# Layer-normalisation shifts computed on GpSimd, with a new order of the steady step, in a four-layer graph network kernel on one Trainium2 core

## Chip, cores and metric

The kernel runs on one core of a Trainium2 chip. The metric is the device time of one execution, in microseconds (us), and lower is better. Engines are named as the profile names them: PE is TensorE, DVE is VectorE, ACT is ScalarE, POOL is GpSimd, and SP is the engine that issues the transfers here. PEld is PE's weight load.

## What is computed

128 graphs of 128 nodes with 256 features pass through four layers. Each begins with a layer normalisation without scale and bias, and a ReLU:

```python
h = maximum(_layernorm(x), 0); x = x + L0(h, adj)   # three hops through a row-normalised exp(score) * adj
h = maximum(_layernorm(x), 0); x = x + L1(h, adj)   # two hypergraph convolutions with an inner layer norm
h = maximum(_layernorm(x), 0); x = x + L2(h, adj)   # a softmax weight for each node, times a value product
h = maximum(_layernorm(x), 0); x = x + L3(h, adj)   # adj @ h / degree, joined with h, times W
# _layernorm(x) = (x - mean) / sqrt(var + 1e-5)
```

The kernel computes the normalised value as `relu(x * rstd + shift)` with `shift = -mean * rstd`.

## The kernel before

The work is cut into 64 pairs of graphs (G = 2). A pair passes through the layers over several steps, as in a pipeline: step i works on pair i - lag, and each function gets its lag `k` (-3 for the first statistics, 3 for the last sum). `Step` (line 260) turns a lag into a semaphore count `s.n(k)` and a buffer slot, and `steps` (line 282) runs the steps -3 to 66. Every engine has its own hand-written list of functions for a step: PE at line 555, ACT at 774, DVE at 1094, POOL at 1216, SP at 315. The engines run their lists in order and meet only at semaphores, so an instruction that waits holds up all that stands behind it in its list. Nothing is planned at run time. In the middle of the run all lags are in work and every step is alike.

Matrix products are made exact by splitting both sides into a high and a low part, with three matmuls for each block (`product`; lines 341, 342 and 343 are its three matmuls). ACT copies a PSUM result to its high part (line 596), and DVE subtracts to get the low part (`rest`, line 808). All eight PSUM banks are in use and shared by products that follow one another.

The functions that matter here, with their lines:

- A normalisation. DVE `norm_stats` (852) runs two `bn_stats` (855) and two `bn_aggr` (860) for the mean and variance of layer 0 to 3. POOL `inverse_std` (1148) adds epsilon (1151) and raises to the power -0.5 (1156); for layer 3, `times_degree` (1159) multiplies by the degree (1163). DVE `norm_shift` (863, instruction at 869) makes the shift. ACT `norm` (621, instruction at 625) writes `normed`. PE transposes it (`turn_h0`, `turn_h2`, `turn_h3`, all line 375), or multiplies with it for layer 1 (`propagate`, 458).
- The transition matrix of layer 0. DVE makes `row_inv` (965), POOL `transition` (1190, instruction 1193) scales, PE `turn_t` (400) transposes, ACT copies `tT_hi`, DVE makes `tT_lo`, and PE `y1` uses them.
- The node sizes. PE `gram` (396), DVE `node_sizes` (909, instructions 912 to 917), ACT `gm_part` (661).
- Layer 1. PE `conv1` makes r, DVE `r_scaled` (997), ACT `r_relu` (712), PE `turn_r`, ACT `rT_part`, DVE `rT_rest`; one step later PE `conv2`, DVE `yp_whole` (1012), PE `propagate2` (493) and DVE `sum2` (1022), which writes x2.
- Layer 2. DVE `w_soft` (1060) and `sum3` (1068), whose two tensor inputs both lie in SBUF, write x3.
- Layer 3. ACT `zb_part` (762), DVE `zb_rest` (811), PE `output`. ACT `aT_part` and DVE `aT_rest` (921) split the transposed adjacency; `aT_rest` too has two SBUF inputs.
- POOL `residual1` (1196) makes `x1b` (1201) and `xh` (1205), two sums of 128x512.

```python
def norm_shift(s, k, layer):                     # DVE, before
    if s.on(k):
        ...
        dve.wait_ge(ready, s.n(k))
        dve.scalar_tensor_tensor(out=shift[layer][:], in0=moments[layer][:, :, 0], scalar=-1.0,
                                 in1=scale[:], op0=ALU.mult, op1=ALU.mult)
```

Of the kernel before, what the change touches and what calls it, by code (L numbers as in the profile page):

```python
# [24 lines left out]
ALU = mybir.AluOpType  # L25
# [11 lines left out]
def build_program(nc, pairs, wk_in, wv0_in, cols_in, w1_in, w2_in, wqkv_in, w3_in, bk_in, b1_in, b2_in, out):  # L37
    G, N, D = 2, 128, 256
# [8 lines left out]
    with ExitStack() as ctx:  # L47
# [59 lines left out]
        moments = [sb(f"moments{n}", [N, G, 2]) for n in range(4)]  # L107
        var_eps = [sb(f"var_eps{n}", [N, G]) for n in range(4)]
        shift = [sb(f"shift{n}", [N, G]) for n in range(4)]
        rstd = [sb(f"rstd{n}", [N, G]) for n in range(4)]  # L110
# [69 lines left out]
        def wide(b):  # L180
# [32 lines left out]
        stored = sem("stored")  # L213
        stats_done, moments_done, var_done, rstd_done, shift_done, normed_done = (
            [sem(f"{name}_done{n}") for n in range(4)]
            for name in ("stats", "moments", "var", "rstd", "shift", "normed"))
        r_mean_done = [sem(f"r_mean_done{g}") for g in range(G)]
# [115 lines left out]
        def _(pe):  # L333
# [221 lines left out]
            def step(s):  # L555
                qkv(s, 2, 1)
                y2(s, -1, 0)
                y2(s, -1, 1)
                output(s, 3, 1)
                mean_k(s, 2, 0)  # L560
                mean_k(s, 2, 1)
                score_rows(s, -1)
                propagate(s, 0, 0)
                propagate(s, 0, 1)
                weight_rows(s, 2)
                conv2(s, 1, 0)
                gram(s, -1)
                conv2(s, 1, 1)
                conv1(s, 0, 0)
                propagate2(s, 1, 0)  # L570
                turn_t(s, -1)
                propagate2(s, 1, 1)
                conv1(s, 0, 1)
                turn_r(s, 0, 0)
                y1(s, -1, 0)
                turn_h3(s, 2)
                y1(s, -1, 1)
                turn_r(s, 0, 1)
                turn_h0(s, -2)
                zb(s, 2, 0)  # L580
                zb(s, 2, 1)
                turn_h2(s, 1)
                y0(s, -1, 0)
                y0(s, -1, 1)
                qkv(s, 1, 0)
                output(s, 2, 0)

            prepare_l0()
            pe.wait_ge(consts, 8)
            steps(pe, step, {1: prepare_l1})  # L590


        @block.scalar
        def _(act):
# [179 lines left out]
            def step(s):  # L774
                qkv_part(s, 2)
                norm1(s, 0)
                y2_part(s, -1)
                out_relu(s, 3)
                leaky_scores(s, -1)
                ph_part(s, 0)  # L780
                score_exp(s, -1)
                weight_exp(s, 2)
                norm0(s, -2)
                gm_part(s, -1)
                tT_part(s, -1)
                r_relu(s, 0, 0)
                norm3(s, 2)
                r_relu(s, 0, 1)
                h3T_part(s, 2)
                rT_part(s, 0, 0)  # L790
                y1_part(s, -1)
                norm2(s, 1)
                rT_part(s, 0, 1)
                aT_part(s, 1)
                h2T_part(s, 1)
                zb_part(s, 2)
                r_squares(s, 0)
                h0T_part(s, -2)

# [5 lines left out]
        def _(dve):  # L805
# [45 lines left out]

            def norm_stats(layer, src, count):
# [10 lines left out]
            def norm_shift(s, k, layer):  # L863

                if s.on(k):
                    scale, ready = (rstd_deg, rstd_deg_done) if layer == 3 else (rstd[layer], rstd_done[layer])
                    dve.wait_ge(moments_done[layer], s.n(k))
                    dve.wait_ge(ready, s.n(k))
                    dve.scalar_tensor_tensor(out=shift[layer][:], in0=moments[layer][:, :, 0], scalar=-1.0,  # L869
                                             in1=scale[:], op0=ALU.mult, op1=ALU.mult)\  # L870
                       .then_inc(shift_done[layer], 1)


            def stats0(s, k):
                if s.on(k):
                    x4_slot = s.slot(k, SLOTS)
                    dve.wait_ge(pair_loaded[x4_slot], s.loads(k))
                    norm_stats(0, x_in[:, x4_slot], s.n(k))

# [102 lines left out]
            def stats1(s, k):  # L982
                if s.on(k):
                    dve.wait_ge(x1_done, s.n(k))
                    norm_stats(1, x1, s.n(k))

# [42 lines left out]
            def stats2(s, k):  # L1029
                if s.on(k):  # L1030
                    dve.wait_ge(x2_done, s.n(k))
                    norm_stats(2, x2[:, s.slot(k, 2)], s.n(k))

# [59 lines left out]

            def step(s):
                stats1(s, 0)
                h0T_rest(s, -1)
                incidence(s, -1)
                norm_shift(s, -2, 0)
                norm_shift(s, 0, 1)
                edge_sizes(s, -1)  # L1100
                scores(s, -1)
                stats0(s, -3)
                weights(s, 2)
                degrees(s, 2)
                y2_rest(s, -1)
# [5 lines left out]
                node_sizes(s, -1)  # L1111
                sum3(s, 2)
                yp_whole(s, 1)
                stats3(s, 2)
                r_scaled(s, 0, 0)
                tT_rest(s, -1)
                sum2(s, 1)
                norm_shift(s, 2, 3)
                r_scaled(s, 0, 1)
                stats2(s, 1)  # L1120
                h3T_rest(s, 2)
                norm_shift(s, 1, 2)
                rT_rest(s, 0, 0)
                y1_rest(s, -1)
                rT_rest(s, 0, 1)
                aT_rest(s, 1)
                h2T_rest(s, 1)
                zb_rest(s, 2)
                sum1(s, -1)
# [5 lines left out]
        def _(pool):  # L1135
# [5 lines left out]
            pool.memset(ident[:], 0.0).then_inc(consts, 1)  # L1141
            pool.wait_ge(consts, 6)
            pool.affine_select(out=ident[:], in_=ident[:], compare_op=ALU.not_equal, fill=1.0, base=0,
                               pattern=[[-1, N]], channel_multiplier=1).then_inc(consts, 2)
            pool.wait_ge(consts, 8)
            pool.memset(qk_sb[:], 1.0).then_inc(zeroed, 1)

            def inverse_std(s, k, layer):
                if s.on(k):
                    pool.wait_ge(moments_done[layer], s.n(k))  # L1150
                    pool.tensor_tensor(var_eps[layer][:], moments[layer][:, :, 1], eps_ln[:], ALU.add)\  # L1151
                        .then_inc(var_done[layer], 1)
                    pool.wait_ge(var_done[layer], s.n(k))
                    if s.past(k + 1):
                        pool.wait_ge(normed_done[layer], s.n(k + 1))
                    pool.tensor_tensor(rstd[layer][:], var_eps[layer][:], minus_half[:], ALU.pow)\  # L1156
                        .then_inc(rstd_done[layer], 1)

            def times_degree(s, k):
# [55 lines left out]

            def step(s):
                r_inverse_std(s, 1)
                inverse_std(s, 0, 1)
                scaled_incidence(s, -1)
                sum4(s, 3)  # L1220
                transition(s, -1)
                inverse_std(s, 2, 3)
                times_degree(s, 2)
                r_mean(s, 0, 1)
                inverse_std(s, 1, 2)
                residual1(s, 0)
                r_mean(s, 0, 0)
                inverse_std(s, -3, 0)

# [60 lines left out]
```

## Time and profile before

| what | value |
|---|---|
| median of 3 runs | 1589.91 us (1589.58 to 1591.74) |
| the profiled execution | 1591.46 us, of which the span from its first to its last instruction is 1589.7 us |
| granted TensorE clock, mean | 0.986 |
| busy: PE, DVE, ACT, POOL | 1510.3, 1276.4, 1068.8, 637.1 us |
| instructions | 33271 |
| read from and written to HBM | 45.49 MB and 16.78 MB, mean 39 GB/s |

The busy times are sums over all steps. Matmuls overlap in the records (a 128x256 matmul is recorded with 0.28 us and the next one starts 0.12 us later), so PE's share overstates what the array does. PE's time is therefore read from start to start.

### The profile page before, as it was taken

The page shows a single profiled execution, that of the slowest core. Times are in us where ns is not written, and L with a number is a line of the kernel's source. Part 1 is how long each engine was busy: PE and PEld are TensorE (multiplying, and loading weights), DVE is VectorE, ACT ScalarE, POOL GpSimd, SP SyncE. Part 2 cuts the span into 40 slices and gives each one's busy share as a digit, 9 for nine tenths or more (in the row PEclk, how much of TensorE's full clock was granted, in tenths as well). Part 3 has the DMA queues.
Part 4 walks back from the last instruction along what each step waited for, and adds up shares of the span by engine and source line. Part 5 has one row for each costly group of instructions (what it writes and reads, how often), then busy time and mean ns, then how long its engine had stood idle before and what let it go on. Part 6 is the DMA issues. An engine that isn't in the chain of part 4 may idle for free.

```text
span 1589.7 us, 33271 instructions
## 1 busy us (share of the span) xinstructions
PE 1510.3 (95%) x11164; PEld 1420.1 (89%) x11164; DVE 1276.4 (80%) x4431; ACT 1068.8 (67%) x2695; POOL 637.1 (40%) x1164
## 2 busy tenths in 40 slices
PE   3699999999999999999999999999999999999984
PEld 3689999999999999999999999999999999999974
DVE  3578888888888888888888888888888888888862
ACT  2467677676777767767677676776776767777652
POOL 1234344344444434434434443443443444444331
PEclk9899999999999999999999999999999999999996
DMA  3110110111111011011011101101101111110000
GB/s 142 34 34 31 48 41 31 47 48 35 37 48 41 31 48 41 31 48 46 27 46 48 41 31 48 41 32 47 41 32 47 48 36 36 48 41 21 21 14 14
DMA packets 29257, 64.40 MB, mean 41 GB/s; under 512 B 3360, under 2 KB 11808, under 8 KB 29088
## 3 DMA queue, kind: packets, MB, share of 16 engines
q1 hardware_dynamic: 29088, 62.28, 11.6%
q8 instruction: 90, 1.47, 0.4%
q14 instruction: 79, 0.65, 0.1%
HBM read 45.49 MB, written 16.78 MB: 39 GB/s over the span
## 4 chain that ended last, share of the span: by engine, by line
PE 62%; DVE 23%; issue 7%; ACT 6%; DMA 0%; POOL 0%; POOLq 0%; SPq 0%; ACTq 0%; DVEq 0%
PE psum L341 14%; PE psum L342 14%; PE psum L343 14%; PE psum L375 6%; PE psum L493 4%; DVE shift L869 4%; PE psum L458 4%; ACT normed L625 3%; DVE yp L1012 3%; DVE ph_lo L808 3%; ACT h3T_hi L596 2%; DVE w_soft L1060 2%; DVE x L1068 2%; DVE w_nmax L1052 2%; DVE alpha L953 2%
## 5 line engine op out<-in xcount | busy, mean ns | idle before, releaser
L341 PE MATMUL psum<-wk_hi,h0T_hi 128*128 128x256 f32 (+1 forms) x768 | 229.4, 299 | 15.7 <-DVE h0T_lo L808 14.8
L342 PE MATMUL psum<-wk_lo,h0T_hi 128*128 128x256 f32 (+1 forms) x768 | 218.9, 285 | 0.0
L343 PE MATMUL psum<-wk_hi,h0T_lo 128*128 128x256 f32 (+1 forms) x768 | 218.6, 285 | 0.0
L1156 POOL TENSOR_TENSOR rstd<-var_eps,minus_half 128x2 f32<-128x2 f32 x256 | 177.6, 694 | 20.0
L625 ACT ACTIVATE normed<-x,shift,rstd 128x256 f32<-128x256 f32 x256 | 139.8, 597 | 50.2 <-DVE shift L869 50.2
L341 PEld LDWEIGHTS psum<-wk_hi,h0T_hi 128*128 128x128 f32 x768 | 146.8, 191 | 17.4 <-DVE h0T_lo L808 16.1
L1151 POOL TENSOR_TENSOR var_eps<-moments,eps_ln 128x2 f32<-128x2 f32 x256 | 50.4, 197 | 266.7 <-DVE moments L860 266.7
L341 PE MATMUL psum<-w_hi,h3T_hi 128*128 128x256 f32 x512 | 150.7, 294 | 5.5 <-DVE h3T_lo L808 3.6
L1213 POOL TENSOR_TENSOR x<-x_relu,x 128x512 f32<-128x512 f32 x64 | 82.0, 1282 | 182.2 <-ACT x_relu L770 182.2
L341 PE MATMUL psum<-w_hi,rT_hi 128*128 128x256 f32 x512 | 155.0, 303 | 0.0
L375 PE MATMUL psum<-ident,normed 128*128 128x128 f32 x768 | 121.1, 281 | 28.8 <-ACT normed L625 28.7
L343 PEld LDWEIGHTS psum<-wk_hi,h0T_lo 128*128 128x128 f32 x768 | 147.5, 192 | 0.0
L342 PEld LDWEIGHTS psum<-wk_lo,h0T_hi 128*128 128x128 f32 x768 | 146.6, 191 | 0.0
L855 DVE BATCH_NORM_STATS2 stats<-x 128x6 f32<-128x256 f32 x384 | 143.4, 416 | 2.2
L342 PE MATMUL psum<-w_lo,rT_hi 128*128 128x256 f32 x512 | 144.8, 283 | 0.0
L343 PE MATMUL psum<-w_hi,rT_lo 128*128 128x256 f32 x512 | 144.7, 283 | 0.0
L342 PE MATMUL psum<-w_lo,h3T_hi 128*128 128x256 f32 x512 | 144.5, 282 | 0.0
L343 PE MATMUL psum<-w_hi,h3T_lo 128*128 128x256 f32 x512 | 144.3, 282 | 0.0
L596 ACT ACTIVATE qk_sb<-psum 128x256 f32<-128x256 f32 x64 | 24.7, 386 | 150.5 <-PE psum L343 150.5
L375 PEld LDWEIGHTS psum<-ident,normed 128*128 128x128 f32 x768 | 87.7, 142 | 42.4 <-ACT normed L625 36.2
L808 DVE TENSOR_TENSOR rT_lo<-psum,rT_hi 128x512 fp32r<-128x512 f32 x128 | 87.6, 685 | 33.6 <-ACT rT_hi L596 33.6
L596 ACT ACTIVATE tT_hi<-psum 128x256 fp32r<-128x256 f32 x64 | 24.5, 383 | 132.9 <-PE psum L404 132.9
(153 smaller groups left out, 5318.3 us busy)
## 6 DMA issues: line engine op xcount, KB each, us to landing
pair_in<-in_pairs SPq DMA_DIRECT2D x64, 512.0 KB, 3.6
out_x<-x SPq DMA_DIRECT2D x64, 256.0 KB, 2.0
aT_late<-in_pairs SPq DMA_DIRECT2D x64, 128.0 KB, 3.5
x<-in_w SPq DMA_DIRECT2D x2, 512.0 KB, 9.2
wk_f<-in_wk SPq DMA_DIRECT2D x1, 770.0 KB, 6.8
w_f<-in_w SPq DMA_DIRECT2D x1, 512.0 KB, 8.6
v_sb<-in_wqkv SPq DMA_DIRECT2D x1, 384.0 KB, 9.6
wv<-in_wv SPq DMA_DIRECT2D x1, 256.0 KB, 3.7
```

What stands on the lines that cost most here:

```text
L341: pe.matmul(dst, lh, rh, start=first, stop=False)
L342: pe.matmul(dst, lh, rl, start=False, stop=False)
L343: last = pe.matmul(dst, ll, rh, start=False, stop=n == len(terms) - 1)
L375: last = pe.transpose(dst[:, n * N:(n + 1) * N], src[:, n], ident[:])
L458: last = pe.matmul(ph_ps[:, n * N:(n + 1) * N], h1[:, g, c * N:(c + 1) * N], gm[:, s.slot(k, SLOTS), g], start=True, stop=True)
L493: last = pe.matmul(conv_ps[:, g], gm[:, s.slot(k, SLOTS), g], yp[:, g], start=True, stop=True)
L596: return nc.scalar.activation(dst, src, func)
L625: last = nc.scalar.activation(normed[layer][:, g], src[:, g], ACT.Relu, bias=shift[layer][:, g:g + 1], scale=scale[:, g:g + 1])
L808: return dve.tensor_tensor(dst, src, hi.bitcast(F32), ALU.subtract)
L855: last = dve.bn_stats(stats[layer][:, g], src[:, g])
L1156: pool.tensor_tensor(rstd[layer][:], var_eps[layer][:], minus_half[:], ALU.pow)\
L1213: pool.tensor_tensor(x4[:], x4_relu[:], x3[:, s.slot(k, 2)], ALU.add)\
```

## The change

The DVE function `norm_shift` is taken out. POOL turns the sign of the mean between epsilon and the power, and multiplies behind the power, so that the shift of each layer is made in POOL's queue. The sign is turned behind the wait for the previous pair's `normed`, which stood after the epsilon sum before too. DVE's `norm_stats` now waits for the previous pair's shift ahead of `bn_aggr`. PE's `turn_h3` gets a wait on x2. The lists of a step are in a new order on PE, ACT, DVE and POOL; SP's is the same.

```diff
 # POOL
+            pool.memset(minus_one[:], -1.0).then_inc(consts, 1)
 def inverse_std(s, k, layer):
     pool.wait_ge(moments_done[layer], s.n(k))
     pool.tensor_tensor(var_eps[layer][:], moments[layer][:, :, 1], eps_ln[:], ALU.add)
-    pool.wait_ge(var_done[layer], s.n(k))
     if s.past(k + 1):
         pool.wait_ge(normed_done[layer], s.n(k + 1))
+    pool.tensor_tensor(mean_neg[layer][:], moments[layer][:, :, 0], minus_one[:], ALU.mult)
+    pool.wait_ge(var_done[layer], s.n(k))
     pool.tensor_tensor(rstd[layer][:], var_eps[layer][:], minus_half[:], ALU.pow)
+    if layer != 3:
+        norm_shift(s, k, layer, rstd[layer], rstd_done[layer])
+def norm_shift(s, k, layer, scale, ready):
+    pool.wait_ge(ready, s.n(k))
+    pool.wait_ge(mean_neg_done[layer], s.n(k))
+    pool.tensor_tensor(shift[layer][:], mean_neg[layer][:], scale[:], ALU.mult)
 def times_degree(s, k):
     ...
+    norm_shift(s, k, 3, rstd_deg[:, :, 0], rstd_deg_done)
 # DVE
-def norm_shift(s, k, layer): ...
 def norm_stats(s, k, layer, src):
     ...
+    if s.past(k + 1):
+        dve.wait_ge(shift_done[layer], s.n(k + 1))
 # PE
 def turn_h3(s, k):
     pe.wait_ge(normed_done[3], s.n(k))
+    pe.wait_ge(x2_done, s.n(1))
```

The lists of a step, before and after (g is written behind the lag, the functions of unchanged place at the head are "..."):

```
PE before:   ... weight_rows, conv2(1,0), gram, conv2(1,1), conv1(0,0), propagate2(1,0), turn_t, propagate2(1,1),
             conv1(0,1), turn_r(0,0), y1(-1,0), turn_h3, y1(-1,1), turn_r(0,1), turn_h0, zb(2,0), zb(2,1),
             turn_h2, y0(-1,0), y0(-1,1), qkv(1,0), output(2,0)
PE after:    ... weight_rows, conv2(1,0), conv2(1,1), gram, turn_h0, conv1(0,0), turn_t, propagate2(1,0),
             propagate2(1,1), conv1(0,1), y1(-1,0), turn_h3, y1(-1,1), turn_r(0,0), turn_r(0,1), zb(2,0), zb(2,1),
             y0(-1,0), turn_h2, y0(-1,1), output(2,0), qkv(1,0)
ACT before:  ... norm0, gm_part, tT_part, r_relu(0), norm3, r_relu(1), h3T_part, rT_part(0), y1_part, norm2,
             rT_part(1), aT_part, h2T_part, zb_part, r_squares, h0T_part
ACT after:   ... norm0, aT_part, gm_part, tT_part, norm3, r_relu(0), h3T_part, r_relu(1), y1_part, rT_part(0), norm2,
             rT_part(1), zb_part, h2T_part, h0T_part, r_squares
DVE before:  stats1, h0T_rest, incidence, norm_shift 0, norm_shift 1, edge_sizes, scores, stats0, weights, degrees,
             y2_rest, weight_max, ph_rest, alphas, row_sums, softmax, node_sizes, sum3, yp_whole, stats3, r_scaled(0),
             tT_rest, sum2, norm_shift 3, r_scaled(1), stats2, h3T_rest, norm_shift 2, rT_rest(0), y1_rest,
             rT_rest(1), aT_rest, h2T_rest, zb_rest, sum1
DVE after:   h0T_rest, stats1, incidence, stats0, scores, edge_sizes, weights, y2_rest, degrees,
             weight_max, ph_rest, alphas, row_sums, softmax, sum3, yp_whole, stats3, node_sizes, r_scaled(0),
             tT_rest, sum2, r_scaled(1), stats2, h3T_rest, y1_rest, rT_rest(0), aT_rest, rT_rest(1),
             zb_rest, h2T_rest, sum1
POOL before: r_inverse_std, inverse_std 1, scaled_incidence, sum4, transition, inverse_std 3, times_degree,
             r_mean(1), inverse_std 2, residual1, r_mean(0), inverse_std 0
POOL after:  inverse_std 1, r_inverse_std, scaled_incidence, sum4, inverse_std 0, transition, inverse_std 3,
             times_degree, inverse_std 2, r_mean(0), residual1, r_mean(1)
```

## Rows read from the trace of the kernel before

**Rows 1.** The page: busy times, and the granted clock in 40 slices.

```profile
PE 1510.3 (95%) x11164; PEld 1420.1 (89%) x11164; DVE 1276.4 (80%) x4431; ACT 1068.8 (67%) x2695; POOL 637.1 (40%) x1164
...
PEclk9899999999999999999999999999999999999996
```

**Rows 2.** DVE's timeline, a step's maximum (start, us): steps 3 and 62 of it.

```profile
120.44 0.43 DVE L1052 TENSOR_REDUCE w_nmax<-psum 128x2 f32<-128x256 f32 x1
...
1503.03 0.42 DVE L1052 TENSOR_REDUCE w_nmax<-psum 128x2 f32<-128x256 f32 x1
```

**Rows 3.** The waits: us in total, times, longest.

```profile
PEld psum L375 <- ACT normed L625: 36.2, 66, 7.1
...
PEld psum L493 <- DVE yp L1012: 32.5, 62, 1.2
```

**Rows 4.** PE's timeline of one steady step: the first stop.

```profile
827.75 0.40 PE L343 MATMUL psum<-w_hi,ph_lo 128*128 128x512 f32 x1
828.22 0.70 PE L493 MATMUL psum<-yp,gm 128*128 128x256 f32 x2
```

**Rows 5.** PE's timeline of the same step: the second stop.

```profile
835.97 0.27 PE L343 MATMUL psum<-w_hi,h3T_lo 128*128 128x256 f32 x1
836.42 0.66 PE L375 MATMUL psum<-ident,normed 128*128 128x128 f32 x4 [0.17 <-ACT normed L625]
836.83 0.36 PE L338 MATMUL psum<-bk_r,ones_r 128*128 128x256 f32 x1
```

**Rows 6.** PE's timeline: the start of qkv(2,1), and of conv2(1,0) in that step.

```profile
841.42 0.34 PE L341 MATMUL psum<-wqkv_hi,h2T_hi 128*128 128x384 f32 x1
...
846.62 0.36 PE L341 MATMUL psum<-w_hi,rT_hi 128*128 128x256 f32 x1
```

**Rows 7.** DVE's timeline, the same step.

```profile
825.49 0.61 DVE L1060 TENSOR_TENSOR w_soft<-w_exp,w_inv 128x2 f32<-128x2 f32 x1
...
827.29 0.87 DVE L1012 SCALAR_TENSOR_TENSOR yp<-psum,r_rstd,bw_all 128x256 f32<-128x256 f32 x2
828.08 0.74 DVE L855 BATCH_NORM_STATS2 stats<-x 128x6 f32<-128x256 f32 x2
...
834.19 0.99 DVE L869 SCALAR_TENSOR_TENSOR shift<-moments,rstd 128x2 f32<-128x2 f32 x1
```

**Rows 8.** POOL's timeline, the same step.

```profile
825.47 0.61 POOL L1193 TENSOR_TENSOR trans<-alpha,row_inv 128x256 f32<-128x256 f32 x1 [1.53 <-DVE row_inv L965]
...
829.46 0.70 POOL L1156 TENSOR_TENSOR rstd<-var_eps,minus_half 128x2 f32<-128x2 f32 x1
...
833.87 1.29 POOL L1201 TENSOR_TENSOR x1b<-x,b_rows 128x512 f32<-128x512 f32 x1
```

**Rows 9.** Two tiles, shift and w_soft: duration in ns, least, median and most.

```profile
L869 DVE SCALAR_TENSOR_TENSOR shift<-moments,rstd x192: 148/153/1136, 16.4 to 1555.4; 128x2 f32<-128x2 f32 x192
...
L1060 DVE TENSOR_TENSOR w_soft<-w_exp,w_inv x64: 160/614/614, 99.1 to 1568.5; 128x2 f32<-128x2 f32 x64
```

**Rows 10.** ACT's timeline of the same step.

```profile
825.10 1.09 ACT L625 ACTIVATE normed<-pair_in,shift,rstd 128x256 f32<-128x256 f32 x2
...
832.95 0.60 ACT L596 ACTIVATE h3T_hi<-psum 128x512 fp32r<-128x512 f32 x1 [0.21 <-PE psum L375]
```

**Rows 11.** Groups by form: busy us, mean ns of one.

```profile
L1205 POOL TENSOR_TENSOR xh<-x1b,normed 128x512 f32<-128x512 f32 x64 | 82.7, 1293 | 5.0
...
L1068 DVE SCALAR_TENSOR_TENSOR x<-v_sb,w_soft,x 128x256 f32<-128x256 f32 x128 | 56.3, 482 | 0.1
L811 DVE SCALAR_TENSOR_TENSOR zb_lo<-psum,deg_inv,zb_hi 128x256 fp32r<-128x256 f32 x128 | 56.1, 480 | 3.9 <-ACT zb_hi L762 3.9
...
L808 DVE TENSOR_TENSOR aT_lo<-aT_late,aT_hi 128x256 fp32r<-128x256 f32 x64 | 26.6, 415 | 1.5 <-ACT aT_hi L596 1.5
```

**Rows 12.** The first steps: ACT's first norm, and POOL's first transition.

```profile
16.61 1.09 ACT L625 ACTIVATE normed<-pair_in,shift,rstd 128x256 f32<-128x256 f32 x2 [1.90 <-DVE shift L869]
...
29.61 0.61 POOL L1193 TENSOR_TENSOR trans<-alpha,row_inv 128x256 f32<-128x256 f32 x1 [4.13 <-ACT normed L625]
```

More of the change, by code:

```diff
@@ L108, in build_program @@
         var_eps = [sb(f"var_eps{n}", [N, G]) for n in range(4)]
+        mean_neg = [sb(f"mean_neg{n}", [N, G]) for n in range(4)]
+        minus_one = sb("minus_one", [N, G])
         shift = [sb(f"shift{n}", [N, G]) for n in range(4)]
@@ L213, in build_program @@
         stored = sem("stored")
-        stats_done, moments_done, var_done, rstd_done, shift_done, normed_done = (
+        stats_done, moments_done, mean_neg_done, var_done, rstd_done, shift_done, normed_done = (
             [sem(f"{name}_done{n}") for n in range(4)]
-            for name in ("stats", "moments", "var", "rstd", "shift", "normed"))
+            for name in ("stats", "moments", "mean_neg", "var", "rstd", "shift", "normed"))
         r_mean_done = [sem(f"r_mean_done{g}") for g in range(G)]
@@ L566, in step @@
                 conv2(s, 1, 0)
+                conv2(s, 1, 1)
                 gram(s, -1)
-                conv2(s, 1, 1)
+                turn_h0(s, -2)
                 conv1(s, 0, 0)
+                turn_t(s, -1)
                 propagate2(s, 1, 0)
-                turn_t(s, -1)
                 propagate2(s, 1, 1)
                 conv1(s, 0, 1)
-                turn_r(s, 0, 0)
                 y1(s, -1, 0)
@@ L577, in step @@
                 y1(s, -1, 1)
+                turn_r(s, 0, 0)
                 turn_r(s, 0, 1)
-                turn_h0(s, -2)
                 zb(s, 2, 0)
                 zb(s, 2, 1)
+                y0(s, -1, 0)
                 turn_h2(s, 1)
-                y0(s, -1, 0)
                 y0(s, -1, 1)
+                output(s, 2, 0)
                 qkv(s, 1, 0)
-                output(s, 2, 0)
             prepare_l0()
-            pe.wait_ge(consts, 8)
+            pe.wait_ge(consts, 9)
             steps(pe, step, {1: prepare_l1})
@@ L850, in prepare_l1, with norm_stats @@
                 rest(w3_lo[:], w3_f, w3_hi[:]).then_inc(weights_done, 1)
-            def norm_stats(layer, src, count):
+            def norm_stats(s, k, layer, src):
+                count = s.n(k)
                 for g in range(G):
@@ L861, in norm_stats @@
                 last.then_inc(moments_done[layer], 1)
[L863 to L871, printed above, removed]
             def stats0(s, k):
@@ L1110, in step @@
                 softmax(s, 2)
-                node_sizes(s, -1)
                 sum3(s, 2)
@@ L1114, in step @@
                 stats3(s, 2)
+                node_sizes(s, -1)
                 r_scaled(s, 0, 0)
@@ L1121, in step @@
                 h3T_rest(s, 2)
-                norm_shift(s, 1, 2)
+                y1_rest(s, -1)
                 rT_rest(s, 0, 0)
-                y1_rest(s, -1)
+                aT_rest(s, 1)
                 rT_rest(s, 0, 1)
-                aT_rest(s, 1)
+                zb_rest(s, 2)
                 h2T_rest(s, 1)
-                zb_rest(s, 2)
                 sum1(s, -1)
@@ L1152, in inverse_std @@
                         .then_inc(var_done[layer], 1)
-                    pool.wait_ge(var_done[layer], s.n(k))
                     if s.past(k + 1):
                         pool.wait_ge(normed_done[layer], s.n(k + 1))
+                    pool.tensor_tensor(mean_neg[layer][:], moments[layer][:, :, 0], minus_one[:], ALU.mult)\
+                        .then_inc(mean_neg_done[layer], 1)
+                    pool.wait_ge(var_done[layer], s.n(k))
                     pool.tensor_tensor(rstd[layer][:], var_eps[layer][:], minus_half[:], ALU.pow)\
                         .then_inc(rstd_done[layer], 1)
+                    if layer != 3:
[3 more added lines that the diff above has]
+                pool.wait_ge(mean_neg_done[layer], s.n(k))
+                pool.tensor_tensor(shift[layer][:], mean_neg[layer][:], scale[:], ALU.mult)\
+                    .then_inc(shift_done[layer], 1)
             def times_degree(s, k):
@@ L1216, in step @@
             def step(s):
+                inverse_std(s, 0, 1)
                 r_inverse_std(s, 1)
-                inverse_std(s, 0, 1)
                 scaled_incidence(s, -1)
                 sum4(s, 3)
+                inverse_std(s, -3, 0)
                 transition(s, -1)
@@ L1223, in step @@
                 times_degree(s, 2)
+                inverse_std(s, 1, 2)
+                r_mean(s, 0, 0)
+                residual1(s, 0)
                 r_mean(s, 0, 1)
[L1225 to L1228, printed above, removed]
             steps(pool, step, {})
```

35 lines of the change are left out of this document (16 added, 19 removed).

## The prediction, made before the changed kernel ran

> **What bounds the kernel now.** The page comes first. PE is busy for 95% of the span; DVE, ACT and POOL have room, and the granted clock is near full speed but for the ends [rows 1]. So the questions are how long PE needs for a step, and where it stops in one. A step is read from DVE's maximum, which comes once in each: from step 3 to step 62, (1503.03 - 120.44) / 59 = 23.43 us [rows 2]. These steps, the one before and the one behind them make about 61 of this kind; the rest fill and drain the pipeline.
>
> The waits name two repeated stops of PE: a weight load waited 62 times for DVE's yp and 66 times for ACT's normed [rows 3]. The timeline gives their size. **First stop**: the last matmul of conv1(0,0) starts at 827.75 and needs 0.23 of issue (its neighbours stand that far apart), yet propagate2 starts at 828.22 and not at 827.98, a loss of 0.24; the restart costs some 0.09 more [rows 4]. I take 0.33. **Second stop**: the last matmul of zb starts at 835.97, so turn_h2 could start at 836.09. It starts at 836.42, and the matmul behind it comes 0.41 later where the same four transposes take 0.35 elsewhere [rows 5]. I take 0.39. Without both, a step is 23.43 - 0.72 = 22.71 us of matmuls that follow one another. That is the floor, since the change leaves every matmul as it is.
>
> The first stop is the place of yp in DVE's list: it starts at 827.29, behind w_soft, node_sizes and sum3 [rows 7]. The second is layer 2's normalisation. DVE's shift for it stands behind h3T_rest and then lasts 0.99, where this product alone takes 0.15 [rows 7, 9]. It ends at 835.18, when POOL's x1b ends (833.87 + 1.29) [rows 8]. w_soft shows the same: 0.61 beside POOL's trans (both end at about 826.1), but 0.16 at its shortest [rows 7 to 9]. So a DVE instruction with two SBUF inputs stands still until a POOL instruction that reads SBUF is done.
>
> **The change, part by part.** I walk through the new lists with T = 0 at the start of qkv(2,1), 841.42 or one step (23.43) earlier, 817.99 [rows 2, 6]. PE's lengths are from start to start on its timeline of this one step, of which rows 4 to 6 are pieces (0.12 for a matmul of 256 columns, 0.18 for 384, 0.23 for 512, 0.11 for a transpose): conv2(1,0) begins at 5.20 [rows 6], both conv2 and gram take 3.39 together, turn_h0 0.44, conv1(g) 1.40, turn_t 0.22, propagate2 0.88, y1(g) 1.07, turn_h3 and turn_h2 0.44 each, turn_r(g) 0.44, zb 1.41, y0(g) 1.19, output 1.05, qkv(1,0) 1.06. PSUM results reach ACT or DVE 0.2 behind the last issue.
>
> 1. *yp.* Up to w_soft DVE does what it did. The transition now comes later on POOL (point 3), so w_soft takes 0.16 and not 0.61; node_sizes (0.48) is moved behind stats3. sum3 starts at 7.7 and not 8.5, and yp is done at 9.4. PE wants it at 10.65, since propagate2 now stands behind turn_h0 and conv1. Stop one goes: **-0.33**.
> 2. *Node sizes.* They end at 10.8; gm follows on ACT at 10.9, tT_hi at 11.2, tT_lo is done at 12.0. y1(-1,0) has moved behind conv1(0,1), to 12.9. ACT waits 2.5 us ahead of gm, in the idle time that it had ahead of tT_hi. Cost 0.
> 3. *Layer 0.* POOL's inverse_std 0 now stands ahead of transition and waits for this step's normed, done at 826.19, T = 8.2 [rows 10]. Then come mean_neg (0.2; sum3 may hold it until 8.6, a piece of it takes 0.48 [rows 11]), the power (0.70), the shift (0.2) and trans (0.61): trans is done at 10.3, where before it ended at 8.1 [rows 8]. turn_t has been moved to 10.4. Cost 0, with 0.1 to spare, the tightest place on POOL.
> 4. *Layer 3.* moments at 10.3, then 0.2 + 0.15 + 0.7 + 0.2 + 0.2 and 0.08 for each wait: the shift is ready at 12.0, normed at 13.1, and turn_h3 comes at 14.0. x2, on which it now waits as well, is done at 12.8. Cost 0.
> 5. *Layer 1's r.* h3T_part now goes ahead of r_relu(1). turn_h3 ends at 14.45, ACT's copy starts at 14.65 and goes on for 0.49, r_relu(1) with its accumulator takes 0.75: r is ready at 15.9. turn_r(0,1) wants it at 15.95. A tie: **+0.05**, between 0 and 0.15.
> 6. *Layer 2.* stats2 ends at 14.8 as before. POOL's shift is ready at 16.2 without standing in DVE's queue or behind x1b, and normed follows rT_part at 18.0. turn_h2 comes at 19.0, behind y0(-1,0). Stop two goes: **-0.39**.
> 7. *aT_rest.* It has two SBUF inputs. Before, it ran when POOL was done with its large sums, in 0.42 [rows 11]. Now rT_rest(0) ends at 17.7, and POOL's xh starts at 17.6 and lasts 1.29 [rows 11]. If xh is first, aT_rest is held until 18.9, rT_rest(1) and zb_rest (0.8) follow, and zb_lo is done at 20.75 where output(2,0) comes at 20.6: a stop of 0.2 with the restart. If aT_rest is first, zb_lo is done at 20.25. **+0.12** as the middle of 0 and 0.25.
> 8. *The turn of the step.* y0 ends at 20.6, sum1 at 21.6, h0T_lo at 22.2, and y2 comes at 23.8. stats1 behind it is done at T = 0.5 of the next step; with 0.2 + 0.15 + 0.7 + 0.2 on POOL the shift is ready at 1.9, where ACT begins norm1 as it did before (2.0). Cost 0. qkv(1,0) has its h2T_lo 0.7 early.
> 9. *New instructions.* A sign product and a shift on POOL four times a step, 8 x 0.2 = 1.6 us, less the four shifts that DVE loses. POOL is busy for 40% [rows 1]; no row shows mean_neg itself, and var_eps of the same size takes 0.20, so 0.15 to 0.3. DVE's new wait for the previous pair's shift was fulfilled a step earlier: 0. No transfer is moved; stats0 reads a pair 1.9 us earlier in the step, a pair asked for a whole step before: 0.
>
> On the two blocked rows [rows 7, 8] the Trainium skill agrees: SBUF — State Buffer, Who interferes with whom, says that a VectorE instruction with two SBUF inputs contends with a GpSimd instruction that reads SBUF, and that the one issued second is fully blocked. By it point 7 is decided by 0.1 us of order, and could be 0.25. Against the change speaks GPSIMD Engine Reference, Engine selection, which sends elementwise work to VectorE, as GpSimd is about half as fast with two inputs; as an estimate of that page each moved product would be 0.3, trans 0.1 later, and the sum -0.50.
>
> Sum: -0.33 - 0.39 + 0.05 + 0.12 = **-0.55 us a step**, times 61 = -33.6 us. **The ends**: the first norm0 waits for a shift that stood behind DVE's weight split, at 16.61; ACT was free at 14.7 [rows 12], -1.8. The first trans waited only for row_inv; now normed0 and a power stand ahead of it, +0.9 in that step [rows 12], perhaps again in the next one. In the drain a shift by way of POOL costs what the way over DVE did. I take 0 for the ends, between -2 and +3. The profiled execution would be 1591.5 - 33.6 = 1558; against the median of the runs, 1.6 lower, 1556.5.
>
> **Rivals.**
> *A, half comes back.* The stops return at the tight places: r at turn_r(0,1) 0.15, zb_lo 0.25 by the port, trans 0.1, in sum 0.5 in place of 0.17. Gain 0.22 to 0.35 a step: 1568 to 1577. For it: three places with 0.1 or less to spare. Against it: PE's shift in time moves ACT, DVE and POOL with it.
> *B, slower: the transition becomes the path.* All layer 0 work on POOL now stands between normed0 and trans. If its four instructions are held by DVE (mean_neg by sum3, the power and the shift by yp and what follows, 0.48 each), trans is done at 11.8, 1.4 late. All behind turn_t moves: 1.4 + 0.17 - 0.72 = +0.85 a step, +50 us, 1640. It decides from trans at 11.0 on, where the step is longer than 23.43. For it: DVE's queue is full from 7.7 to 13. Against it: yp reads PSUM and one SBUF tensor, and in this step POOL's power took 0.70 beside r_scaled, of the same kind [rows 8].
> *C, nothing.* DVE was not full, and if the two stops are only renamed (normed still last), the time stays at 1590. Against it: both have over 0.9 us to spare in the walk.
>
> **How the numbers follow.** Forecast 0.65 (1546 to 1567), A 0.20, C 0.04, B 0.11 for B and milder forms of it. The floor bounds the good side: 61 x 0.72 = 43.9 and 2 at the ends give 1544; the range starts at 1546. It ends at 1575, with most of A. 0.2%, 3.2 us, is about what a measurement of this kernel can tell from no change. Faster 0.86, within it 0.04, slower 0.10.
>
> **What would show it.** Right: a step near 22.9 us; no waits of PE for yp and few for normed; w_soft at 0.16; trans ending close to turn_t. aT_lo above 0.42, or a wait for zb_lo, shows point 7; a wait for r shows point 5. Wrong: a repeated wait of PE for trans or for tT_lo (B, or point 2), or for normed.

## The result and the profile after

| | before | changed |
|---|---|---|
| median of the runs | 1590.83 us (1589.58 to 1592.26, 4 runs) | 1544.47 us (1541.59 to 1545.21, 4 runs) |
| span of the profiled execution | 1589.7 | 1542.7 |
| one step, steady | 23.43 | 22.715 |

The ratio is 0.9705, with a 95% interval of 0.9688 to 0.9722. The change is faster, as forecast, but by 46 us and not by 34. The median lies 1.5 us below the low end of the range, 1546.0.

The page, with the lines that answer to [rows 1]:

```profile
PE 1481.8 (96%) x11164; PEld 1427.4 (93%) x11164; DVE 1195.2 (77%) x4175; ACT 1052.4 (68%) x2695; POOL 735.5 (48%) x1677
...
PEclk9999999999999999999999999999999999999996
```

PE has the same 11164 matmuls. DVE lost 256 instructions and 81 us, POOL gained 513 and 98. Some of DVE's 81 us were standing still (0.99 for 0.15 in layer 2's shift, 0.61 for 0.16 in w_soft [rows 7, 9]).

The page also follows the chain of work that ended last back to the start of the run and shares it out by engine. Before and after:

```profile
PE 62%; DVE 23%; issue 7%; ACT 6%; DMA 0%; POOL 0%; POOLq 0%; SPq 0%; ACTq 0%; DVEq 0%
PE 94%; ACT 2%; DVE 2%; issue 1%; POOL 1%; DMA 0%; POOLq 0%; SPq 0%; ACTq 0%
```

Hardly anything but PE is left in it.

DVE's timeline, one maximum a step as in [rows 2]; the three are those of steps 2, 3 and 62:

```profile
93.59 0.42 DVE L1047 TENSOR_REDUCE w_nmax<-psum 128x2 f32<-128x256 f32 x1
...
116.29 0.42 DVE L1047 TENSOR_REDUCE w_nmax<-psum 128x2 f32<-128x256 f32 x1
...
1456.39 0.42 DVE L1047 TENSOR_REDUCE w_nmax<-psum 128x2 f32<-128x256 f32 x1
```

A step is (1456.39 - 116.29) / 59 = 22.714 us, which is the 22.71 that the prediction worked out as the floor. So in a steady step PE does not stop anywhere. The waits of the weight loads say the same; this is the head of the list, in place of [rows 3] (us in total, times, longest):

```profile
PEld psum L343 <- DVE h0T_lo L811: 13.6, 3, 6.7
PEld psum L377 <- ACT normed L628: 13.6, 5, 7.1
PEld psum L354 <- DMA wk_f<-in_wk: 8.9, 1, 8.9
PEld psum L343 <- DVE zb_lo L814: 5.2, 3, 2.1
```

Look at the counts first: 3, 5, 1 and 3 are waits of the fill and the drain. Nothing stands there 60 times. normed fell from 66 waits to 5, and yp is gone from the head.

**Where the 47.0 us of span went.** Before, the maximum of step 2 started at 97.16:

```profile
97.16 0.41 DVE L1052 TENSOR_REDUCE w_nmax<-psum 128x2 f32<-128x256 f32 x1
```

From step 2 to step 62 it was 1503.03 - 97.16 = 1405.87 us [rows 2], and is 1456.39 - 93.59 = 1362.80: **-43.07**. Up to step 2 it is 93.59 for 97.16: **-3.57**. The rest is behind step 62: **-0.36**. Counted as in the prediction, 61 steps of 0.718 are 43.8, and the ends gave 3.2.

**One steady step.** T = 0 is where qkv(2,1) starts; the next one starts at 814.93, so this one's zero is 814.93 - 22.715 = 792.215. POOL's timeline, in place of [rows 8]:

```profile
800.50 0.35 POOL L1147 TENSOR_TENSOR mean_neg<-moments,minus_one 128x2 f32<-128x2 f32 x1 [2.18 <-ACT normed L628]
800.81 0.69 POOL L1150 TENSOR_TENSOR rstd<-var_eps,minus_half 128x2 f32<-128x2 f32 x1
801.58 0.20 POOL L1159 TENSOR_TENSOR shift<-mean_neg,rstd 128x2 f32<-128x2 f32 x1
801.73 0.61 POOL L1197 TENSOR_TENSOR trans<-alpha,row_inv 128x256 f32<-128x256 f32 x1
...
808.44 1.29 POOL L1205 TENSOR_TENSOR x1b<-x,b_rows 128x512 f32<-128x512 f32 x1
809.81 1.51 POOL L1209 TENSOR_TENSOR xh<-x1b,normed 128x512 f32<-128x512 f32 x1
```

DVE's timeline of the same step, in place of [rows 7]:

```profile
799.72 0.16 DVE L1055 TENSOR_TENSOR w_soft<-w_exp,w_inv 128x2 f32<-128x2 f32 x1
799.91 0.88 DVE L1063 SCALAR_TENSOR_TENSOR x<-v_sb,w_soft,x 128x256 f32<-128x256 f32 x2
800.71 0.87 DVE L1007 SCALAR_TENSOR_TENSOR yp<-psum,r_rstd,bw_all 128x256 f32<-128x256 f32 x2
...
809.74 0.41 DVE L811 TENSOR_TENSOR aT_lo<-aT_late,aT_hi 128x256 fp32r<-128x256 f32 x1
...
811.22 0.88 DVE L814 SCALAR_TENSOR_TENSOR zb_lo<-psum,deg_inv,zb_hi 128x256 fp32r<-128x256 f32 x2
```

PE's timeline, in place of [rows 4]: the last matmul of conv1(0,0), turn_t, propagate2, and further on the first of output(2,0):

```profile
802.41 0.39 PE L345 MATMUL psum<-w_hi,ph_lo 128*128 128x512 f32 x1
802.64 0.38 PE L406 MATMUL psum<-ident,trans 128*128 128x128 f32 x2
802.85 1.03 PE L495 MATMUL psum<-yp,gm 128*128 128x256 f32 x4
...
812.80 0.28 PE L343 MATMUL psum<-w_hi,h3T_hi 128*128 128x256 f32 x1
```

Read the three together. The transition ends at 801.73 + 0.61 = 802.34 and turn_t starts at 802.64, with neither a gap nor a slow restart ahead of it: 0.3 lie between. yp starts at T 8.5 and its first half of 0.4 is there long before propagate2 at T 10.6. zb_lo ends at 812.10 and output wants it at 812.80: 0.7 lie between.

### The profile page after: what moved, and what is told of

It is laid out like the page before. It is cut to its first block, busy times and chain, and to the rows that moved or that the text cites. A ratio compares the mean times of both kernels' runs of the same rounds, so it can differ in the third digit from the quotient of the medians.

```text
span 1542.7 us, 33592 instructions
## 1 busy us (share of the span) xinstructions
PE 1481.8 (96%) x11164; PEld 1427.4 (93%) x11164; DVE 1195.2 (77%) x4175; ACT 1052.4 (68%) x2695; POOL 735.5 (48%) x1677
## 4 chain that ended last, share of the span: by engine, by line
PE 94%; ACT 2%; DVE 2%; issue 1%; POOL 1%; DMA 0%; POOLq 0%; SPq 0%; ACTq 0%
PE psum L345 23%; PE psum L343 23%; PE psum L344 23%; PE psum L377 9%; PE psum L460 4%; PE psum L495 3%; PE psum L398 2%; PE psum L519 2%; PE psum L340 1%; PE psum L430 1%; PE psum L406 1%; PE psum L529 1%; ACT normed L628 1%; DMA wk_f<-in_wk 0%; POOL rstd L1150 0%
## 5 line engine op out<-in xcount | busy, mean ns | idle before, releaser
L343 PE MATMUL psum<-wk_hi,h0T_hi 128*128 128x256 f32 (+1 forms) x768 | 222.7, 290 | 13.5 <-DVE h0T_lo L811 12.6
L343 PE MATMUL psum<-w_hi,rT_hi 128*128 128x256 f32 x512 | 149.7, 292 | 0.0
L377 PE MATMUL psum<-ident,normed 128*128 128x128 f32 x768 | 117.2, 276 | 16.2 <-ACT normed L628 16.2
L599 ACT ACTIVATE gm<-psum 128x256 f32<-128x256 f32 x64 | 24.6, 384 | 147.4 <-DVE node_inv L912 147.4
L1147 POOL TENSOR_TENSOR mean_neg<-moments,minus_one 128x2 f32<-128x2 f32 x256 | 58.3, 228 | 137.8 <-ACT normed L628 137.8
L343 PE MATMUL psum<-w_hi,ph_hi 128*128 128x512 f32 x256 | 118.1, 461 | 0.0
L811 DVE TENSOR_TENSOR y_lo<-psum,y_hi 128x512 fp32r<-128x512 f32 x128 | 88.2, 689 | 34.9 <-ACT y_hi L599 34.9
```

Source lines behind the costliest of these rows:

```text
L343: pe.matmul(dst, lh, rh, start=first, stop=False)
L377: last = pe.transpose(dst[:, n * N:(n + 1) * N], src[:, n], ident[:])
L811: return dve.tensor_tensor(dst, src, hi.bitcast(F32), ALU.subtract)
L1147: pool.tensor_tensor(mean_neg[layer][:], moments[layer][:, :, 0], minus_one[:], ALU.mult)\
```

## The experiments

All were timed in 3 rounds beside the kernel before, whose median in the three groups of four was 1589.47, 1590.05 and 1590.44. A step is the distance of DVE's maxima in the steady part.

| run | median us | ratio to before | step | what PE or its weight load waits for in each step |
|---|---|---|---|---|
| a1_shift_only | 1564.45 | 0.9837 [0.982, 0.9854] | 23.04 | yp |
| a3_nodes_late | 1596.68 | 1.0045 [1.0029, 1.0061] | 23.53 | normed, r, yp (0.15) |
| a4_both_small | 1559.24 | 0.98 [0.9778, 0.9821] | 22.96 | r, yp (0.16) |
| a5_order_only | 1568.48 | 0.9866 [0.9849, 0.9882] | 23.00 | normed at turn_h3 (0.16), y_lo at y0 (0.14) |
| x_dve | 1612.59 | 1.0149 [1.0134, 1.0164] | 23.78 | h2T_lo, r, yp |
| x_pe | 1714.89 | 1.0784 [1.0768, 1.08] | 25.39 | zb_lo, normed, yp, y_lo |
| x_pe_dve | 1653.57 | 1.0404 [1.0388, 1.0419] | 24.40 | zb_lo, y_lo |
| x_pe_act_dve | 1554.25 | 0.9776 [0.976, 0.9792] | 22.87 | zb_lo, by 0.05 |
| b1_pow_twice | 1572.45 | 0.9886 [0.9868, 0.9904] | 23.16 | trans |
| b3_trans_first | 1543.49 | 0.9709 [0.9695, 0.9724] | 22.71 | nothing |
| c1_no_bias | 1530.89 | 0.9627 [0.9609, 0.9644] | 22.46 | nothing |
| c2_bias_pool | 1532.94 | 0.9644 [0.9628, 0.966] | 22.48 | nothing |

### The two halves of the change

**a1_shift_only**: every engine's list as before, the shifts moved to POOL.

```diff
-                norm_shift(s, -2, 0)
-                norm_shift(s, 0, 1)
...
+                    pool.tensor_tensor(mean_neg[layer][:], moments[layer][:, :, 0], minus_one[:], ALU.mult)\
...
+                        norm_shift(s, k, layer, rstd[layer], rstd_done[layer])
```

> The kernel before with its old lists; only the four shifts go to POOL behind the power (sign turned there), with the waits of the change on DVE and on PE's turn_h3. Theory T1 (two separate stops, each with its own cure): the second stop (0.39 us a step, turn_h2 waiting for layer 2's normed) goes, the first (yp, 0.33) stays: 61 x 0.39 = 24 us less and 2 to 3 less in the first steps, 1563 to 1567. Rival T2 (only the new lists count): 1588 to 1591, the stops as before. Rival T3 (DVE was the bound and any relief of it counts): both stops shrink, 1550 or less.

The step fell by 23.43 - 23.04 = 0.39: stop two at its full price, and no more. What the new lists add to it is 23.04 - 22.71 = 0.33, the price of stop one. The normed row shrank to the ends, the yp row stayed:

```profile
PEld psum L495 <- DVE yp L1018: 33.1, 62, 1.2
...
PEld psum L377 <- ACT normed L628: 12.1, 4, 7.2
```

In its fill, step 2's maximum starts at 94.11, 3.05 us earlier than before, with the old lists.

**a5_order_only**: the new lists, the shifts still on DVE (0 and 1 behind incidence, 3 behind sum2, 2 behind h3T_rest).

> The changed kernel with its new lists, but the shifts on DVE (0 and 1 behind incidence, 3 behind sum2, 2 behind h3T_rest), POOL without sign and shift. T1: layer 2's shift has two SBUF inputs and meets POOL's x1b at T = 16.1; if it is held until x1b ends (17.4), y1_rest and rT_rest come 1.2 later, y1_lo is done near 18.2 where y0(-1,0) comes at 17.8: a stop of 0.3 to 0.5 a step, 1562 to 1575; if it gets in ahead of x1b, no stop, 1545. T2: 1544, as the changed kernel.

So the order alone brings 0.43 a step. What it lacks is 0.29, found by setting its step against the change's, matmul by matmul: turn_h3 starts 0.11 late and restarts 0.05 slower, and the first bias matmul of y0(-1,0) starts 0.03 late with a restart of 0.11. Only the second was expected, at 0.3 to 0.5; the time came into the expected 1562 to 1575 with the help of the first. The second is again the shift of layer 2. DVE's timeline:

```profile
1144.75 1.29 DVE L873 SCALAR_TENSOR_TENSOR shift<-moments,rstd 128x2 f32<-128x2 f32 x1
1145.97 0.68 DVE L811 TENSOR_TENSOR y_lo<-psum,y_hi 128x512 fp32r<-128x512 f32 x1
```

A product of 128x2 takes 1.29 us, until POOL's x1b (1144.74, 1.28), which started 0.01 ahead of it, is done, and y_lo behind it is late.

The two halves, 25.0 us (a1) and 21.0 (a5), come to about the 46.4 of the change, but by accident. In the steady step they bring 0.39 and 0.43, and together only 0.72. In the fill the order alone costs, and only with the shifts on POOL does it not; step 2's maximum of a5 starts 1.92 later than before:

```profile
99.08 0.42 DVE L1055 TENSOR_REDUCE w_nmax<-psum 128x2 f32<-128x256 f32 x1
```

**a3_nodes_late and a4_both_small**: the smallest edit that ought to cure stop one, alone and with the shifts on POOL.

```diff
                 softmax(s, 2)
-                node_sizes(s, -1)
                 sum3(s, 2)
                 yp_whole(s, 1)
+                node_sizes(s, -1)
```

> The kernel before with one edit: node_sizes stands behind yp_whole in DVE's list, so yp starts 0.48 us earlier; the shifts stay on DVE. T1: the first stop (0.33) goes and the second stays: 1590 - 20 = 1570, in the range 1568 to 1573. T2 expects the same here, since a list was changed. T3: no load is taken off DVE, so 1590.

> The edits of the two runs beside it together, and otherwise the old lists. T1: both stops go, a step is at the floor of 22.7 us: 1544 to 1549, as the whole change. T2: the rest of the new lists is missing, so at least 1560.

Both missed. yp was cured (62 waits of the weight load of 0.16 are left, and PE's matmuls follow one another there), but alone the edit made the kernel slower, and with the shifts on POOL it won 5 us and not 16 to 20. PE's weight loads of a4 show the next one in line:

```profile
PEld psum L377 <- ACT r L715: 30.1, 63, 0.5
...
PEld psum L495 <- DVE yp L1018: 11.2, 62, 1.2
```

node_sizes delays r_pre, and PE comes to turn_r(0,0) earlier: the weight load waits 0.48 in each step, and PE itself starts there 0.2 late. The step is 22.96, so the new stop and its restart take back 0.25 of the 0.33. In a3 the weight load waits 0.47 for r as well, and 0.44 for normed where it was 0.37 before; that the step came out 0.10 longer than before is not taken apart further. My walk had looked for r at turn_r(0,1) in the new lists, and not at turn_r(0,0) in the old ones.

### Which lists belong together

All four have the shifts on POOL. The new lists are those of DVE alone, of PE alone, of PE and DVE, and of PE, ACT and DVE; all others are those of before.

> The shifts on POOL as in the change, DVE's list the new one, the lists of PE, ACT and POOL those of before. Theory (DVE's list cures only yp, and r is then the next stop, as in the fourth run, 1559.2, since PE still comes to turn_r early): a weight load waits some 60 times for r, few for yp, time 1557 to 1562. Rival (r was late because of DVE's order in the fourth run, and the new list of DVE mends that too): no repeated wait for r, 1546 to 1550.

> The shifts on POOL, PE's list the new one, the lists of ACT, DVE and POOL those of before. PE wants yp 1 us later and r 1 us later than before, so those two stops should be gone. Theory (the lists belong together): turn_h2 now comes 0.9 us later, the copies of h2T stand ahead of those of zb on ACT and DVE, and output(2,0) now comes before qkv(1,0): zb_lo is done at about 21.1 where output wants it at 20.6, a stop of 0.3 to 0.5 each step, time 1560 to 1575. Rival (PE's list alone is the cure): step 22.72, time 1544 to 1549.

> The shifts on POOL, the lists of PE and DVE the new ones, those of ACT and POOL as before. Theory (the lists belong together): ACT still has h2T_part ahead of zb_part, so zb_hi is ready only behind turn_h2, near 20.3 to 20.6 of a step in which output(2,0) wants it at 20.6: small stop or none, time 1545 to 1556. Rival (ACT's list is as needed as DVE's): a repeated wait for zb_hi of over 0.3, time above 1560.

> The change but for the order of POOL's list, which is that of before (inverse_std 0 last, the transition ahead of it). The tight place of the transition behind the power of layer 0 (0.25 to spare in the changed kernel) is gone, w_soft should take 0.61 again beside trans. If PE's matmuls are the floor, the steady step is 22.715 all the same and the time within 1 us of the changed kernel, 1543 to 1546. If w_soft's 0.45 comes through to yp and propagate2, or x1b between the r_means delays layer 2, a step of 22.8 to 23.0 and 1550 to 1560.

x_dve was forecast at 1557 to 1562. The weight load waits 0.48 a step for r as expected, but 0.75 for h2T_lo came on top, which I had not looked for: PE's old list has qkv(1,0) ahead of output(2,0), DVE's new one h2T_rest behind zb_rest. It took 1612.6. x_pe was forecast at 1560 to 1575 and took 1714.9. It has the stop that was expected, zb_lo, at three times its size (1.35), and the stop for yp, expected to go, stayed with 0.44, beside 0.39 for normed and 0.34 for y_lo. x_pe_dve, forecast at 1545 to 1556, came to 1653.6, and shows the stop for zb_lo plainly. ACT's timeline of it:

```profile
1136.26 0.60 ACT L599 ACTIVATE h2T_hi<-psum 128x512 fp32r<-128x512 f32 x1 [0.93 <-PE psum L377]
1136.75 0.83 ACT L765 ACTIVATE zb_hi<-psum,deg_inv 128x256 fp32r<-128x256 f32 x2
```

and PE's weight load at output(2,0):

```profile
1138.55 0.19 PEld L343 LDWEIGHTS psum<-w_hi,h3T_hi 128*128 128x128 f32 x1 [1.34 <-DVE zb_lo L814]
```

ACT waits 0.93 for turn_h2, which PE's new list has behind y0(-1,0), while zb, which lies ready, stands behind it in ACT's list. I had put zb_hi's end at or just ahead of the point where output(2,0) comes. It ended at 1137.58, where PE could have gone on at 1137.25, so 0.33 behind. Above all I had left out zb_lo, which follows it with 0.88 more and is what PE waits for. Of the sets that were run, only the one with three engines' lists at once is faster than the shifts alone.

x_pe_act_dve differs from the change in POOL's list alone, and in it aT_rest is held as point 7 of the prediction had it, though by x1b and not by xh. DVE's timeline:

```profile
1204.33 1.29 DVE L811 TENSOR_TENSOR aT_lo<-aT_late,aT_hi 128x256 fp32r<-128x256 f32 x1
1205.79 0.69 DVE L811 TENSOR_TENSOR rT_lo<-psum,rT_hi 128x512 fp32r<-128x512 f32 x1 [0.18 <-ACT rT_hi L599]
1206.51 0.88 DVE L814 SCALAR_TENSOR_TENSOR zb_lo<-psum,deg_inv,zb_hi 128x256 fp32r<-128x256 f32 x2
```

PE's timeline at output(2,0), the matmul of y0 ahead of it first:

```profile
1207.27 0.28 PE L345 MATMUL psum<-y_hi,tT_lo 128*128 128x256 f32 x1
1207.44 0.39 PE L343 MATMUL psum<-w_hi,h3T_hi 128*128 128x256 f32 x1
1207.67 0.27 PE L344 MATMUL psum<-w_lo,h3T_hi 128*128 128x256 f32 x1
```

In POOL's old list r_mean(0,1) goes ahead of inverse_std(1,2) and waits for ACT's second r:

```profile
1202.68 0.19 POOL L1186 TENSOR_TENSOR r_nmean<-r_sum,hid_ninv 128x1 f32<-128x1 f32 x1 [3.48 <-ACT r L715]
...
1204.04 1.29 POOL L1218 TENSOR_TENSOR x1b<-x,b_rows 128x512 f32<-128x512 f32 x1
```

So x1b starts 3.40 ahead of output(2,0) and not 4.36 as in the change (812.80 - 808.44), and aT_lo, issued at 1204.33, stands until 1205.62, which is 0.29 behind x1b's end. zb_lo ends at 1207.39 and PE starts 0.05 late and restarts 0.11 slower (0.17 and 0.23 from start to start where neighbours stand 0.12 apart). That is the whole difference of the step, 22.87 - 22.715 = 0.155. Set against the change's step, matmul by matmul, no other place differs. My main expectation here, 1543 to 1546, missed. The time came into the range of the slower case, but by neither of its two causes: w_soft's 0.45 cost nothing, and layer 2's normed was in time. It was x1b, by what it does to DVE.

### How tight the places are

**b1_pow_twice**: a second power ahead of layer 0's.

```diff
+                    if layer == 0:
+                        pool.tensor_tensor(pow_extra[:], var_eps[layer][:], minus_half[:], ALU.pow)
                     pool.tensor_tensor(rstd[layer][:], var_eps[layer][:], minus_half[:], ALU.pow)
```

> The changed kernel with a second power of layer 0 (its result goes nowhere) ahead of the true one, so that POOL's transition ends 0.70 to 0.78 later. Theory (the transition has 0.25 to spare ahead of turn_t, and from there on every tenth is PE's): a repeated wait of PE for trans of about 0.5, with the restart 0.6 a step, 61 steps, time 1572 to 1582. Rival (PE or the queues have more room at this place than the walk says, as the allowances for r and zb_lo did not come): below 1555. Second rival (the delay moves tT and y1 too and is paid twice): above 1595.

```profile
PEld psum L407 <- POOL trans L1200: 45.9, 61, 1.7
```

1572.45 and a step of 23.16: 0.70 more work on POOL cost 0.44, so about 0.26 was free, a little less than the gap of 0.3 between the transition and turn_t in the changed kernel. The weight load waits 0.7 in each step, which is more than the step lost: a wait in the list is not yet its price. The mechanism of rival B is real and starts there.

**b3_trans_first**: the transition ahead of inverse_std(-3,0) again.

```diff
-                inverse_std(s, -3, 0)
                 transition(s, -1)
+                inverse_std(s, -3, 0)
```

> The changed kernel with the transition ahead of layer 0's inverse_std on POOL, as it was before. DVE's w_soft should take 0.61 again beside trans, and yp start 0.45 later, at 9.2 of the step, done at 9.9, where PE wants it at 10.65. Theory (both orders leave PE without a stop; the exchange in the change is not needed): the steady step stays 22.715; the first transition no longer waits behind a power, so the fill may be up to 1 us shorter: 1543 to 1545. Rival (layer 0's shift, now behind trans, makes norm0 and turn_h0 late, or yp comes too late): a step of 22.8 or more, above 1550.

The same step, and step 2's maximum at 93.01 in place of 93.59: this exchange of the change brings nothing, and costs 0.6 us in the fill. w_soft takes 0.61 again in it and yp starts 0.45 later in the step, without a stop, so the quicker w_soft of point 1 was no part of the cure. As a whole time, 1543.49 is no difference that these runs resolve.

**c1_no_bias and c2_bias_pool**: is PE the only bound left, and can its work be given away? c1 leaves the bias of the first layer out of the result.

```diff
                                    + [(tT_hi[:, g], tT_lo[:, g], y1_hi[:, g], y1_lo[:, g])],
-                                   bk_r[:])
+                                   None)
```

In c2 POOL adds the bias to y2_lo, and y1 waits for that:

```diff
+            def bias_y2(s, k):
+                if s.on(k):
...
+                    pool.wait_ge(y2_done, s.n(k))
+                    pool.tensor_tensor(y2_lo[:], y2_lo[:].bitcast(F32),
+                                       bk_sum[:].unsqueeze(1).broadcast_to([N, G, D]), ALU.add)\
+                        .then_inc(y2_biased, 1)
...
                 sum4(s, 3)
+                bias_y2(s, -1)
                 inverse_std(s, -3, 0)
```

> The changed kernel without the two matmuls a step that add the bias bk in y0 (the three biases of the first layer are left out of the result). Theory (PE's matmuls follow one another without a stop, so the step is as long as its matmuls): a step of 22.715 - 2 x 0.12 = 22.48, time 1529 to 1531. Rival (other engines set the step as well, places with 0.05 to 0.1 to spare turn into stops): 22.6 to 22.7, 1536 to 1544.

> The bias is taken from PE and given to POOL's idle time: each row of the transition sums to 1, so the sum of the three biases, added to y2_lo by one POOL instruction of 128x512, comes through y1 and y0 unchanged. It stands behind sum4, where POOL is idle for 2.2 us, and needs 1.29; y1 wants y2_lo 4 us later. One more load at the start, of 393 KB. Theory (floor): 22.48 a step and up to 1 us in the fill, 1529 to 1533. Rival (the port): DVE's instructions with two SBUF inputs beside it (row_inv's neighbours, softmax, sum3) stand still for up to 1.29, yp or trans comes late, 22.6 to 23.1 a step, 1537 to 1568.

In the steady step both came as the floor says: 22.46 and 22.48 for 22.715, two matmuls of 0.12 less. c1's step 2 starts at 96.40 all the same, 2.8 later than the change's, so its whole time gained less than its steps; what delays its fill is not shown. c2 computes the whole result and is the fastest version here, 1532.94 us (1530.88 to 1534.51): 3.6% under the kernel before, [0.9628, 0.966], where the change has 0.9688 at best. POOL's timeline shows how it fits:

```profile
1217.80 1.29 POOL L1177 TENSOR_TENSOR y_lo<-y_lo,bk_sum 128x512 fp32r<-128x512 f32 x1
1219.06 0.24 POOL L1147 TENSOR_TENSOR var_eps<-moments,eps_ln 128x2 f32<-128x2 f32 x1
1220.17 0.19 POOL L1151 TENSOR_TENSOR mean_neg<-moments,minus_one 128x2 f32<-128x2 f32 x1 [0.87 <-ACT normed L632]
```

The add fills a gap in which POOL waited for normed, and 0.87 of it is still left.

## Why the prediction missed

The direction, the two stops, their prices and the floor held. What failed is the allowance of +0.17 a step for points 5 and 7, which measured 0, and the term for the ends, taken at 0, which measured -3.2. So -33.6 us was forecast for the profiled execution and -47.0 came; the two terms make up the 13.4 between them.

- **Points 5 and 7, +0.05 and +0.12 a step, cost nothing**: 61 x 0.168 = 10.2 us. They were middles of "nothing" and "a stop" at two near ties, and the kernel had no stop at either. *Point 5*: the second r's accumulator ended at T 15.8 and turn_r(0,1), four transposes behind 807.67, came at 15.9; the walk said 15.9 and 15.95. *Point 7*: aT_lo was issued at 809.74 and xh at 809.81. So DVE went first by 0.07 where I had POOL first by 0.1, and xh was the one held, 1.51 for 1.29, with nobody waiting for it. The walk could not tell these two orders apart; that the good one came, in nearly all steps (aT_lo's median is 0.416), was luck as far as the forecast goes. zb_lo also had 0.7 to spare rather than 0.35. x_pe_act_dve shows what a held aT_rest costs, though by x1b: 0.155 a step, within the 0 to 0.25 that the point had given.
- **The ends, 0 forecast, -3.2 measured.** The term of -1.8 was right: the first norm0 starts at 14.59 for 16.61 [rows 12], since its shift no longer stands behind DVE's weight split. I gave it back against delays of trans of +0.9 once or twice. It came once, and smaller: of the lead of 2.0 the first sum1 had 0.98 left (39.22 for 40.20), and 0.58 of that loss is the place of the transition, as b3_trans_first has this sum1 at 38.64. The second sum1 had 1.68 again (57.16 for 58.84), and the stretch from there to step 2 gained 1.9 more, for which the sum had nothing beyond the price of the two stops. PE's timeline shows two waits of before there, and then the first of them in the change:

```profile
70.23 0.58 PE L341 MATMUL psum<-wk_hi,h0T_hi 128*128 128x258 f32 x1 [7.19 <-DVE h0T_lo L808]
...
87.74 0.66 PE L375 MATMUL psum<-ident,normed 128*128 128x128 f32 x4 [1.77 <-ACT normed L625]
```

```profile
67.63 0.58 PE L343 MATMUL psum<-wk_hi,h0T_hi 128*128 128x258 f32 x1 [6.27 <-DVE h0T_lo L811]
```

The first is 0.92 shorter, since h0T_rest now stands ahead of stats1 in DVE's list; a5_order_only has 6.27 too, and a1_shift_only 7.19 as before. The second is stop two in the fill, where zb does not run yet and PE comes to turn_h2 earlier: 1.77, where the same row of a steady step has 0.17 [rows 5]. The change has no wait there; smaller new ones (0.54 for y_lo at 84.01, 0.22 for h2T_lo at 87.32) and what else differs leave 0.97 of gain behind 70.23. So the order has its part in the ends as well as the shifts.
- **The range** failed at a step of its own. Its text worked out 1544 as the good end (61 x 0.72 and 2 at the ends) and then started the range at 1546. By its own bounds 1544.47 was inside, by 0.5 us, and even there the ends had given 3.2 and not 2.

Point by point for the rest. 1: yp is done at T 9.4 as forecast, w_soft takes 0.16; stop one gone. 2: gm waited for node_inv, 2.33 for the 2.5 forecast, and nobody for it. 3: the transition ended at T 10.13 (forecast 10.3) and turn_t came at 10.43 (10.4). 4 and 8: no wait. 6: stop two gone, -0.39 by itself in a1. 9: mean_neg and shift take 0.20 as taken; beside sum3, mean_neg took 0.35. Rival A did not come, in any place. Rival B was some 0.26 away (b1). Rival C fell.

One thing the prediction did not see at all: it treated the moves of the lists as things that cost or save at their own place. a3, x_dve, x_pe and x_pe_dve are slower than the kernel before, by up to 125 us, and a4 gains only 5 us over the shifts alone. Moving yp's predecessors does not bring the gain of stop one; a new schedule does, in which r, zb and h2T come in time too.

## What to carry to other kernels

When the trace gives the length of the work without stops (here 22.71 us from start to start of the matmuls), and a walk of the new order finds every place in time, even if barely, forecast that floor as the likeliest, and put the near ties into the range, each as on or off, and not as a half price in the sum. A stop can be several times as long in the fill, where parts of the step are missing (here 1.77 for 0.17), so walk the first steps too. A wait that is cured shows the next one in line on the same engine: list for each cured stop what has the least to spare behind it, in the order that is then in force. When an order is changed on several in-order queues, it is one change: test it whole, and look in the idle time of the engine with room (here POOL, 2.2 us a step) for work that can be taken from the one that bounds.

## What the runs showed of the hardware

- **Where a DVE instruction with two SBUF inputs meets a POOL sum, the one issued second is held, even 0.07 us behind.** DVE's aT_lo, issued 0.07 ahead of POOL's xh, took its usual 0.41, and xh 1.51 for 1.29. The other way round (x_pe_act_dve), a POOL sum that had started 0.29 before gave aT_lo 1.29, and in a5_order_only 0.01 was enough. The Trainium skill, SBUF — State Buffer, Who interferes with whom, says that issue order decides which one is blocked; these rows agree in both directions. They agree less well that the block is full: aT_lo had 0.34 to run when xh was issued, and xh took 0.22 longer.
- **A tiny product can take 1.29 us**: DVE's shift of 128x2 beside x1b in a5_order_only, where it takes 0.15 alone.
- **Small products on POOL are cheap**: 0.195 us for 128x2 with two inputs, 0.15 on DVE, a ratio of 1.3. The Trainium skill, GPSIMD Engine Reference, Engine selection, puts elementwise work with two inputs at about half VectorE's speed. As an estimate from that page, each would take 0.3 and the transition end 0.1 later; the trace shows 0.2, and the measurement decides.
- **A late matmul costs its lateness and a restart of 0.11**: 0.05 late at output(2,0) in x_pe_act_dve became 0.155 in the step. The list of waits shows none of it (4 waits for zb_lo in the whole run); the starts of neighbouring matmuls do. In a5 a lateness of 0.03 cost 0.14.
